# A recurrent attention and expert kernel: score additions moved to DMA, three units projected at other steps, and one VectorE instruction moved within each step

## The chip, the cores and the metric

The kernel runs on one core of one Trainium2 chip. The metric is device time in microseconds of one execution. Three executions of the kernel before took 581.18, 583.72 and 585.00 us; their median is 583.72 us.

## The reference

For 32 x 256 tokens of width 128 the function normalises each row to `xn`, computes an attention branch `s` and an expert branch, and returns `x + s * silu(expert)`.

```python
xn = _layernorm(x)
# attention: qkvw = xn @ w_qkvw, cut in 16 pieces and regrouped; head size 2, and a sequence
# of 16 after the reshape, so each score is a sum of two products (q0*k0 + q1*k1)
scores = q @ k.swapaxes(-2, -1) * scale
attn = softmax(scores)
s = (attn @ v).swapaxes(1, 2).reshape(B, S, dim) * w @ w_out
# experts: each token goes to the one of 8 experts with the largest score
feats = xn2.reshape(-1, 128)              # xn2: a layer norm inside the expert
y = xs + relu(h @ W1[e].T + b1[e]) @ W2[e].T + b2[e]
out = alpha * y + (1 - alpha) * feats     # alpha = sigmoid of the chosen expert's score
result = x + s * silu(out)
```

The attention has no large matrix product: heads have size 2, and VectorE forms the products element by element. The experts are four plain matrix stages on 72 tiles of 128 sorted tokens.

## The kernel before

**Stages.** A front normalises all 64 row tiles, transposes W1 and W2, and routes the tokens (`route_max`, `route_ahead`, `route_first`, `route_second` on VectorE, 64 indirect scatters of rows by GpSimd). Then 32 steps `n` (`NS = 32`) follow, each with one 128 x 2048 slab of scores. The expert tiles are spread over the steps by the table `FFN`, from step 2 to step 28.

**One slab.** For slab `n`, VectorE writes the first product q0*k0 (`product_a`, L1290) into the slab in EXY and the second q1*k1 (`product_b`, L1298) into the one buffer Bb. Their sum is made in one of two ways. `add_on_vector` (L1307) does it on VectorE. `add_score` (L569) does it by a DMA from GpSimd's queue that accumulates Bb into EXY; each landing adds 16 to the semaphore `added`. The slabs 0, 1 and 2 go by VectorE (`DVE_ADDS = 3`), the others by DMA. Since there is one Bb, `product_b(n)` waits until the addition of slab `n - 1` has landed. Then `halve` (L1324, four times) takes the maximum, `subtract` (L1332) subtracts it, ScalarE computes the exponential (`exp`, L742) and `exp_v(n, 0)`, `exp_v(n, 1)` (L1344) multiply it by v. TensorE sums the three slabs (`sum_parts`, L999), ScalarE copies the sums (L792), TensorE sums them again (`sum_quads`, L1011), and VectorE divides (`invert` L1352, `weigh` L1358, `result` L1369).

**One step on VectorE** (step `n`): both products of slab n+3, the halvings of slab n+2 with the division of slab n-1 set between them, `subtract` of n+2, and the two `exp_v` of slab n+1. No product is left from step 29 on.

**GpSimd's queue** is in order: 27 scatters (L550), then in each step one `add_score`, two additions of expert rows (L556), some scatters by the table `SCATTERS`, and more expert rows. An instruction that waits holds all behind it.

**ScalarE's queue** is in order too: in step `n` first `exp(n + 1)`, then the copy of the sums, the copies of q, k, v for later slabs, the expert tiles' copies, the copies of a unit's transposes, then the gates (L730, silu, in the numbers of `GATES`; a table load stands wherever the function changes between exponential and silu).

**Units.** A group of two slabs' results is a unit; 16 units are multiplied by `w_out`. The first 12 are projected four at a time. The last four go alone: `fill("one_oT")` (L870, 64 small products that transpose), a copy by ScalarE, `project_alone` (L980), which writes the PSUM tile `part_ps` that `sum_parts` also uses, and another copy (L649). Units 12, 13 and 14 are handled in steps 27, 29 and 31 (`unit_alone`), unit 15 at the end. `order(n)` says behind which expert tile of the step the projection and `sum_quads` stand. `PRODUCTS` says how many units VectorE multiplies by their gate (L1414, and L1420 for the last six) in a step.

## Time and profile before

| | |
|---|---|
| median of the three executions | 583.72 us |
| the profiled execution | 583.17 us |
| its span | 581.3 us |
| mean granted TensorE clock | 0.93 of full |
| VectorE busy | 554.1 us, 95% |
| TensorE busy | 475.7 us, 82% |
| ScalarE busy | 362.6 us, 62% |
| GpSimd busy | 313.8 us, 54% |

The span is the time from the first to the last instruction; 1.9 us of the execution lie around it. A row of a timeline gives start, duration, engine, line, operation, output and inputs, a count when several instructions are merged, and in brackets the idle time before it with what ended it. The names of engines in rows are PE (TensorE), DVE (VectorE), ACT (ScalarE), POOL (GpSimd) and SP.

### The profile page before, as it was taken

How to read it: one execution, taken by the hardware profiler on the slowest of the kernel's cores; microseconds unless marked ns; L12 is line 12 of the kernel's file. 1: busy time of each engine (PE TensorE's matmuls, PEld its weight loads, DVE VectorE, ACT ScalarE, POOL GpSimd, SP SyncE). 2: the span in 40 equal slices, each digit the busy share in tenths (PEclk: the TensorE clock that was granted, in tenths of full speed). 3: DMA queues.
4: the chain of work that ended last, by engine and by line, in shares of the span. 5: the costliest groups of instructions: out<-in, count | busy, mean ns of one | idle time of the engine just before them, and what ended most of it. 6: DMA issues, size and time to landing. Idle time of an engine off the chain costs nothing.

```text
span 581.3 us, 18906 instructions
## 1 busy us (share of the span) xinstructions
PE 475.7 (82%) x7575; PEld 362.5 (62%) x7575; DVE 554.1 (95%) x703; ACT 362.6 (62%) x860; POOL 313.8 (54%) x249
## 2 busy tenths in 40 slices
PE   1666767259899999989899989898988898989855
PEld 1445665226677767767677767676766676776534
DVE  6997999999999999999999999999999999999776
ACT  3787443434866666767766667586666575656562
POOL 4578888788788888624244252222442522545152
PEclk9898756787999999999999999999999999989786
DMA  9999925656779878676688686666776866668799
GB/s 245 293 371 323 330 99 182 151 127 144 163 153 223 181 161 172 155 147 131 136 195 181 130 176 127 122 126 123 149 154 121 173 139 129 134 134 186 212 198 209
DMA packets 88821, 101.79 MB, mean 175 GB/s; under 512 B 6624, under 2 KB 71712, under 8 KB 84896
## 3 DMA queue, kind: packets, MB, share of 16 engines
q0 software_dynamic: 22832, 46.82, 43.3%
q1 hardware_dynamic: 65808, 53.73, 33.0%
q8 instruction: 62, 1.02, 0.7%
q14 instruction: 23, 0.19, 0.1%
q10 hardware_dynamic: 96, 0.03, 0.0%
HBM read 45.87 MB, written 28.47 MB: 128 GB/s over the span
## 4 chain that ended last, share of the span: by engine, by line
DVE 47%; PE 21%; issue 15%; ACT 7%; DMA 5%; POOL 2%; SPq 1%; ACTq 0%; DVEq 0%
DVE EXY L1344 13%; DVE Bb L1298 8%; DVE EXY L1290 7%; PE part_ps L999 7%; DVE WW L1324 7%; PE bank L1024 3%; PE bank L1034 3%; DVE WW L1352 2%; DMA WW<-w_dram 2%; PE bank L870 2%; PE bank L875 1%; DMA z_dram<-EXY 1%; DVE EXY L1307 1%; DVE EXY L1149 1%; PE bank L1011 1%
## 5 line engine op out<-in xcount | busy, mean ns | idle before, releaser
L556 POOL DMA_INDIRECT z_dram<-XH x72 | 131.0, 1819 | 47.6 <-ACT XH L762 29.6
L999 PE MATMUL part_ps<-EXY,ident 32*32 32x384 f32 x4096 | 127.1, 523 | 26.5 <-DVE EXY L1344 22.3
L1344 DVE TENSOR_TENSOR EXY<-EXY,VW 128x2048 f32<-128x2048 f32 x64 | 143.6, 2284 | 2.5 <-ACT EXY L742 2.5
L550 POOL DMA_INDIRECT xs_dram<-XH,slot x64 | 109.8, 1715 | 19.5 <-issue 19.5
L999 PEld LDWEIGHTS part_ps<-EXY,ident 32*32 32x32 f32 x4096 | 70.2, 106 | 73.6 <-issue 28.8
L569 POOL DMA_DIRECT2D EXY<-Bb x29 | 27.6, 950 | 150.2 <-DVE Bb L1298 150.2
L755 ACT ACTIVATE WW<-bank,WW 128x128 f32<-128x128 f32 x288 | 82.1, 370 | 36.1 <-PE bank L1024 36.1
L1024 PE MATMUL bank<-WW 128*128 128x128 f32 x576 | 79.0, 280 | 11.1 <-ACT WW L755 7.5
L792 ACT ACTIVATE parts<-part_ps 128x1536 f32<-128x1536 f32 x32 | 46.3, 1448 | 61.9 <-PE part_ps L999 61.9
L1034 PE MATMUL bank<-WW 128*128 x576 | 82.5, 287 | 0.6 <-ACT WW L755 0.6
L1024 PEld LDWEIGHTS bank<-WW 128*128 128x128 f32 x576 | 71.7, 195 | 14.9 <-issue 10.6
L1298 DVE TENSOR_TENSOR Bb<-QK 128x2048 f32<-128x2048 f32 x32 | 73.1, 2284 | 3.3 <-DMA z_dram<-EXY 3.3
L1290 DVE TENSOR_TENSOR EXY<-QK 128x2048 f32<-128x2048 f32 x32 | 73.1, 2284 | 0.0
L1034 PEld LDWEIGHTS bank<-WW 128*128 128x128 f32 x576 | 70.6, 193 | 2.8 <-issue 0.8
L875 PEld LDWEIGHTS bank<-wq,xnT 128*128 128x128 f32 x512 | 61.8, 197 | 16.4 <-issue 11.7
L875 PE MATMUL bank<-wq,xnT 128*128 128x128 f32 x512 | 68.5, 287 | 2.0 <-ACT QK L649 0.9
L1332 DVE TENSOR_TENSOR EXY<-EXY,WW 128x2048 f32<-128x2048 f32 x30 | 68.8, 2292 | 1.0
L742 ACT ACTIVATE EXY<-EXY 128x2048 f32<-128x2048 f32 x32 | 61.2, 1913 | 12.1 <-DVE EXY L1332 12.1
L1324 DVE TENSOR_TENSOR WW<-WW 128x512 f32<-128x512 f32 (+2 forms) x90 | 40.0, 445 | 0.1
L762 ACT ACTIVATE XH<-bank,XH 128x128 f32<-128x128 f32 x72 | 27.2, 378 | 19.2 <-PE bank L1034 14.5
L1352 DVE RECIPROCAL WW<-bank 128x128 f32<-128x128 f32 x32 | 30.4, 951 | 7.4 <-PE bank L1011 7.4
L1324 DVE TENSOR_TENSOR WW<-EXY 128x1024 f32<-128x1024 f32 x30 | 36.6, 1220 | 0.0
(178 smaller groups left out, 624.9 us busy)
## 6 DMA issues: line engine op xcount, KB each, us to landing
EXY<-Bb POOLq DMA_DIRECT2D x29, 1024.0 KB, 8.2
WW<-w_dram SPq DMA_DIRECT2D x72, 258.0 KB
xs_dram<-Bb POOLq DMA_DIRECT2D x6, 780.0 KB, 9.7
XH<-xs_dram SPq DMA_DIRECT2D x72, 65.0 KB, 2.7
z_dram<-EXY SPq DMA_DIRECT2D x8, 512.0 KB, 6.6
out<-in_L_attn_x SPq DMA_DIRECT2D x8, 512.0 KB, 11.8
EXY<-in_L_attn_x SPq DMA_DIRECT2D x7, 512.0 KB, 5.3
x_bg<-in_L_attn_x SPq DMA_DIRECT2D x6, 512.0 KB
```

The lines of the kernel that those rows point to most:

```text
L550: pool.indirect_dma_start(out=xs_dram, out_offset=bass.IndirectOffsetOnAxis(ap=slot[:, t:t + 1], axis=0), in_=xhat[:, home(t), :], in_offs ...
L556: pool.indirect_dma_start(out=z_dram, in_=ysb[:, k % NYS, :], in_offset=None, out_offset=bass.IndirectOffsetOnAxis(ap=xs[:, k % NXS, D + 1 ...
L755: act.activation(hT[:, k % 2, c, :], hT_ps[:, c * P:(c + 1) * P], ACT.Relu, bias=w1slot[:, k % NW1, F + c:F + c + 1]).then_inc(h_ready, 1)
L875: ins = pe.matmul(dst[:, h * NR * C:(h + 1) * NR * C], tok[:, hh * j + h, :], wq[:, i * NR * C:(i + 1) * NR * C], start=True, stop=True)
L999: ins = pe.matmul(part_ps[cols, i, 0:3 * N], ident[rows, rows], triple(n)[rows, :, key * N:(key + 1) * N], start=(g == 0), stop=(g == H // ...
L1024: ins = pe.matmul(hT_ps[:, c * P:(c + 1) * P], w1slot[:, k % NW1, c * P:(c + 1) * P], xsT[:, k % 2, :], start=True, stop=True)
L1034: ins = pe.matmul(y_ps, hT[:, k % 2, c, :], W2s[:, bass.ds(e * F + c * P, D)], start=False, stop=(c == FC - 1))
L1290: return dve.tensor_tensor(view(triple(n)[:, e_at(n), :]), queries(QK[:, m, 0, 0, p0:p0 + HP, :]), keys(QK[:, m, 0, 1, p0:p0 + HP, :]), AL ...
L1298: dve.tensor_tensor(view(Bb[:, :]), queries(QK[:, m, 1, 0, p0:p0 + HP, :]), keys(QK[:, m, 1, 1, p0:p0 + HP, :]), ALU.mult).then_inc(prod_r ...
L1324: own.inc(dve.tensor_tensor(top[:, 0:half], src[:, 0:half], src[:, half:2 * half], ALU.max))
L1332: dve.tensor_tensor(s.rearrange("p (g n) -> p g n", g=H), s.rearrange("p (g n) -> p g n", g=H), top[:, 0:N].unsqueeze(1).broadcast_to([P, ...
L1344: ins = dve.tensor_tensor(view(triple(n)[:, ev_at(n) + d, :]), view(triple(n)[:, e_at(n), :]), keys(VW[:, m, d, 0, p0:p0 + HP, :]), ALU.mult)
```

## The change

The additions of slabs 1 and 2 go by DMA too, and are set ahead of scatters 9 and 17 of GpSimd's queue. VectorE's front is written in another order. In the steps `subtract` stands between the two `exp_v`. Units 12, 13 and 14 are handled in steps 27, 28 and 30, with the transposes behind the step's first expert tile, `sum_quads` behind the second and the projection behind the third. Two counts of gates and products go up by one.

```diff
-DVE_ADDS = 3
+DVE_ADDS = 1
+EARLY_ADDS = {9: 1, 17: 2}
+ALONE_AT = {NS - 5: FIRST_ALONE, NS - 4: FIRST_ALONE + 1, NS - 2: FIRST_ALONE + 2}
-GATES = {NS - 3: 3, NS - 2: 9, NS - 1: 2}
-PRODUCTS = {NS - 2: 2, NS - 1: 8}
+GATES = {NS - 3: 3, NS - 2: 10, NS - 1: 2}
+PRODUCTS = {NS - 2: 2, NS - 1: 9}
 def unit_alone(n):
-    return (n - 3) // 2 if n % 2 and (n - 3) // 2 >= FIRST_ALONE else None
+    return ALONE_AT.get(n)
+def alone_step(unit):
+    return min([n for n in ALONE_AT if ALONE_AT[n] == unit] + [NS - 1])
 def order(n):
-    if n == NS - 1:
+    if unit_alone(n) is not None:
         return 2, -1, 1
-    if late_uses(n) or unit_alone(n) is not None:
+    if late_uses(n):
         return 1, -1, 2
     return 0, -1, 1
...
             for t in range(SCATTER_FIRST):
+                if t in EARLY_ADDS:
+                    add_score(EARLY_ADDS[t])
                 scatter(t)
             for n in range(NS):
-                if n < NS - DVE_ADDS:
-                    add_score(n + DVE_ADDS)
+                if n + 3 < NS:
+                    add_score(n + 3)
...
-            exp(1)
             for u in range(E, 2 * E):
                 evac_w(u)
+            exp(1)
...
-                if n % 2 == 0 and unit_alone(n - 1) is not None:
+                if unit_alone(n - 1) is not None:
                     pe.wait_ge(proj_ready, unit_alone(n - 1) + 1)
...
             pe.wait_ge(route_ready, 2)
+            pe.wait_ge(w1_ready, 2)
...
+            route_max(1)
             dve.wait_ge(xhat_pool, NG)
             for n in range(NXN):
                 dve.wait_ge(xn_out[n], 16 * ((NG + NXN - 1 - n) // NXN))
-            for n in range(2):
...
+            dve.wait_ge(zeroed, 16 * (FT // FILL))
+            product_b(0, 0)
+            add_on_vector(0)
+            halve_and_subtract(0)
+            product_a(1, 1)
+            product_b(1, 1)
+            route_ahead(1)
+            exp_v(0, 0)
+            exp_v(0, 1)
             route_second()
...
-            exp_v(0, 0)
-            exp_v(0, 1)
             product_a(2, 2)
             product_b(2, 2)
-            add_on_vector(2)
+            halve_and_subtract(1)
...
                 if n + 3 < NS:
                     product_a(n + 3, (n + 3) % NQ)
+                    if n == 0:
+                        exp_v(1, 0)
+                        exp_v(1, 1)
                     product_b(n + 3, (n + 3) % NQ)
...
                     halved = halve(n + 2, SZ // 16, halved)
+                if 0 < n < NS - 1:
+                    exp_v(n + 1, 0)
+                if up:
                     subtract(n + 2, halved)
-                if n + 1 < NS:
-                    exp_v(n + 1, 0)
+                if 0 < n < NS - 1:
                     exp_v(n + 1, 1)
```

GpSimd's queue before, from the last DMA of the bias to step 2; L550 is a scatter, L569 an addition of scores:

```order
L545 DMA b2x<-EXY 1x8x128 x3
L550 DMA xs_dram<-XH,slot 9216x130 x27
L569 DMA EXY<-Bb 128x2048
L550 DMA xs_dram<-XH,slot 9216x130 x7
L569 DMA EXY<-Bb 128x2048
```

And the same piece in the changed kernel, where L559 is the scatter and L578 the addition:

```order
L554 DMA b2x<-EXY 1x8x128 x3
L559 DMA xs_dram<-XH,slot 9216x130 x9
L578 DMA EXY<-Bb 128x2048
L559 DMA xs_dram<-XH,slot 9216x130 x8
L578 DMA EXY<-Bb 128x2048
L559 DMA xs_dram<-XH,slot 9216x130 x10
L578 DMA EXY<-Bb 128x2048
```

Two additions now stand among the first 27 scatters, and ten scatters stand between the addition of slab 2 and that of slab 3.

TensorE's queue before, from `sum_parts` of step 29 to the end; L870 is the transpose of a lone unit, L980 its projection, L999 `sum_parts`, L1011 `sum_quads`:

```order
L999 MATMUL part_ps<-EXY,ident 32x384 x64
L870 MATMUL bank<-perm_q,OO 32x32 x64
L980 MATMUL part_ps<-XH,OO 128x128 x16
L1011 MATMUL bank<-parts,quad 32x384 x4
L999 MATMUL part_ps<-EXY,ident 32x384 x64
L1011 MATMUL bank<-parts,quad 32x384 x4
L999 MATMUL part_ps<-EXY,ident 32x384 x64
L870 MATMUL bank<-perm_q,OO 32x32 x64
L1011 MATMUL bank<-parts,quad 32x384 x4
L980 MATMUL part_ps<-XH,OO 128x128 x16
L870 MATMUL bank<-perm_q,OO 32x32 x64
L980 MATMUL part_ps<-XH,OO 128x128 x16
```

In the changed kernel from the projection of unit 13, at the end of step 28 (L881 transpose, L991 projection, L1010 `sum_parts`, L1022 `sum_quads`):

```order
L991 MATMUL part_ps<-XH,OO 128x128 x16
L1010 MATMUL part_ps<-EXY,ident 32x384 x64
L1022 MATMUL bank<-parts,quad 32x384 x4
L1010 MATMUL part_ps<-EXY,ident 32x384 x64
L881 MATMUL bank<-perm_q,OO 32x32 x64
L1022 MATMUL bank<-parts,quad 32x384 x4
L991 MATMUL part_ps<-XH,OO 128x128 x16
L1010 MATMUL part_ps<-EXY,ident 32x384 x64
L1022 MATMUL bank<-parts,quad 32x384 x4
L881 MATMUL bank<-perm_q,OO 32x32 x64
L991 MATMUL part_ps<-XH,OO 128x128 x16
```

Unit 13 has left step 29, unit 14 has moved from step 31 to step 30, and each projection now stands directly ahead of the next `sum_parts`.

ScalarE's queue in the changed kernel from step 29's gates to step 31's copy of the sums (L741 gates, L753 the exponential, L803 the copy of the sums, L660 the copies of unit 14):

```order
L741 ACT_TABLE_LOAD
L741 ACTIVATE WW<-WW 128x512 x3
L753 ACT_TABLE_LOAD
L753 ACTIVATE EXY<-EXY 128x2048
L803 ACTIVATE parts<-part_ps 128x1536
L660 ACTIVATE OO<-bank 128x16x8x4
L660 ACTIVATE OO<-part_ps 128x512
L741 ACT_TABLE_LOAD
L741 ACTIVATE WW<-WW 128x512
L741 ACTIVATE xnT<-xnT 128x512
L741 ACTIVATE WW<-WW 128x512 x4
L741 ACTIVATE x_bg<-x_bg 128x512 x4
```

Before, step 30 had no unit, and its gates followed the copy of the sums at once; now both copies of unit 14 stand ahead of them.

## Rows read from the trace of the kernel before

**Rows 1.** The page's part on busy time: engine, us, share, instructions.
```profile
PE 475.7 (82%) x7575; PEld 362.5 (62%) x7575; DVE 554.1 (95%) x703; ACT 362.6 (62%) x860; POOL 313.8 (54%) x249
```

**Rows 2.** Who waited for whom, VectorE, longest entry: us in total, times, longest.
```profile
DVE WW L1352 <- PE bank L1011: 7.4, 3, 4.2
```

**Rows 3.** VectorE's timeline in step 2: the last halving and the subtraction.
```profile
139.30 0.28 DVE L1324 TENSOR_TENSOR WW<-WW 128x128 f32<-128x128 f32 x1
139.62 2.29 DVE L1332 TENSOR_TENSOR EXY<-EXY,WW 128x2048 f32<-128x2048 f32 x1
```

**Rows 4.** VectorE's timeline in the front and step 1.
```profile
58.89 2.29 DVE L1298 TENSOR_TENSOR Bb<-QK 128x2048 f32<-128x2048 f32 x1 [3.27 <-DMA z_dram<-EXY]
...
63.54 0.42 DVE L1166 TENSOR_REDUCE OO<-OO 128x32 f32<-128x256 f32 x1
...
65.71 1.22 DVE L1324 TENSOR_TENSOR VW<-EXY 128x1024 f32<-128x1024 f32 x1
...
68.48 2.29 DVE L1332 TENSOR_TENSOR EXY<-EXY,VW 128x2048 f32<-128x2048 f32 x1
...
82.84 0.16 DVE L1240 TENSOR_SCALAR OO<-OO 128x8 f32<-128x8 f32 x1
...
91.44 4.48 DVE L1344 TENSOR_TENSOR EXY<-EXY,VW 128x2048 f32<-128x2048 f32 x2
...
118.68 2.29 DVE L1298 TENSOR_TENSOR Bb<-QK 128x2048 f32<-128x2048 f32 x1
```

**Rows 5.** GpSimd's timeline: scatters beside small and beside large VectorE instructions, one addition.
```profile
86.58 1.12 POOL L550 DMA_INDIRECT xs_dram<-XH,slot  x1 [0.30 <-issue]
...
94.86 1.90 POOL L550 DMA_INDIRECT xs_dram<-XH,slot  x1 [0.30 <-issue]
...
107.49 0.97 POOL L569 DMA_DIRECT2D EXY<-Bb  x1 [1.68 <-DVE Bb L1298]
```

**Rows 6.** The additions of scores (L569), from issue to landing, 29 of them.
```profile
DMA to landing us min/median/max: 7.1/8.2/10.2
```

**Rows 7.** Timelines of VectorE and ScalarE at the end of step 11.
```profile
273.72 2.29 DVE L1332 TENSOR_TENSOR EXY<-EXY,WW 128x2048 f32<-128x2048 f32 x1
276.20 4.49 DVE L1344 TENSOR_TENSOR EXY<-EXY,VW 128x2048 f32<-128x2048 f32 x2 [0.18 <-ACT EXY L742]
...
274.20 1.91 ACT L742 ACTIVATE EXY<-EXY 128x2048 f32<-128x2048 f32 x1
```

**Rows 8.** TensorE's timeline, `sum_parts` of step 23.
```profile
444.45 3.61 PE L999 MATMUL part_ps<-EXY,ident 32*32 32x384 f32 x128 [0.95 <-DVE EXY L1344]
```

**Rows 9.** TensorE's timeline from step 27 on.
```profile
507.82 3.56 PE L999 MATMUL part_ps<-EXY,ident 32*32 32x384 f32 x125
...
535.73 3.29 PE L999 MATMUL part_ps<-EXY,ident 32*32 32x384 f32 x115
...
543.85 2.09 PE L980 MATMUL part_ps<-XH,OO 32*128 32x128 f32 x32 [0.71 <-ACT OO L649]
...
557.38 4.79 PE L999 MATMUL part_ps<-EXY,ident 32*32 32x384 f32 x120 [2.34 <-DVE EXY L1344]
...
566.81 1.30 PE L1011 MATMUL bank<-parts,quad 128*32 128x384 f32 x8
```

**Rows 10.** ScalarE's timeline, steps 29 to 31: table load, gates, copy of sums.
```profile
546.62 1.28 ACT L730 ACT_TABLE_LOAD   x1
...
556.51 2.17 ACT L730 ACTIVATE WW<-WW 128x512 f32<-128x512 f32 x4
...
562.48 1.45 ACT L792 ACTIVATE parts<-part_ps 128x1536 f32<-128x1536 f32 x1 [2.24 <-PE part_ps L999]
```

**Rows 11.** VectorE's timeline, the last division and the last instruction; TensorE's last projection.
```profile
568.15 0.96 DVE L1352 RECIPROCAL WW<-bank 128x128 f32<-128x128 f32 x1 [4.23 <-PE bank L1011]
...
577.70 0.69 DVE L1420 TENSOR_TENSOR xnT<-xnT,Bb 128x512 f32<-128x512 f32 x1
...
573.82 2.06 PE L980 MATMUL part_ps<-XH,OO 32*128 32x128 f32 x32 [0.69 <-ACT OO L649]
```

More of the change, by code:

```diff
@@ L147, in ring_uses @@
         uses += step_uses(n)
-        uses += [("one_oT", unit_alone(n), 0)] if unit_alone(n) is not None else []
         for m in range(MOST):
@@ L152, in ring_uses @@
                 uses += [("y", at + m, 0)]
+            if m == 0 and unit_alone(n) is not None:
+                uses += [("one_oT", unit_alone(n), 0)]
             if m == late:
@@ L807, in _ @@
                     alone = unit_alone(n)
-                    if alone is not None:
-                        evac("one_oT", alone, 0, next_bank("one_oT", alone, 0))
                     ffn = ffn_tiles(bg, q)
@@ L813, in _ @@
                             ffn_tile(ffn[m])
+                        if m == 0 and alone is not None:
+                            evac("one_oT", alone, 0, next_bank("one_oT", alone, 0))
                         if m == late:
@@ L975, in project_alone @@
                 pe.wait_ge(proj_ready, unit)
-                pe.wait_ge(part_ready, min(2 * unit + 4, NS))
+                pe.wait_ge(part_ready, alone_step(unit) + 1)
                 for j in range(4):
@@ L1078, in _ @@
                     alone = unit_alone(n)
-                    if alone is not None:
-                        fill("one_oT", alone, 0, next_bank("one_oT", alone, 0))
                     late, sums, quads = order(n)
@@ L1085, in _ @@
                             ffn_tile(ffn[m])
+                        if m == 0 and alone is not None:
+                            fill("one_oT", alone, 0, next_bank("one_oT", alone, 0))
                         if m == late:
@@ L1370, in result, with halve_and_subtract @@
                                   VW[:, q // 2, :, 1, HP * (q % 2):HP * (q % 2) + HP, :], ALU.mult).then_inc(f_ready, 1)
-            dve.wait_ge(xhat_pool, NG)
-            for n in range(NXN):
-                dve.wait_ge(xn_out[n], 16 * ((NG + NXN - 1 - n) // NXN))
-            for n in range(2):
-                if n:
-                    product_a(n, n)
-                else:
-                    dve.wait_ge(zeroed, 16 * (FT // FILL))
-                product_b(n, n)
-                add_on_vector(n)
-                if n == 0:
-                    route_max(1)
-                else:
-                    route_ahead(1)
+            def halve_and_subtract(n):
                 halved = None
@@ L1389, in _ @@
                 subtract(n, halved)
+            route_max(1)
+            dve.wait_ge(xhat_pool, NG)
+            for n in range(NXN):
+                dve.wait_ge(xn_out[n], 16 * ((NG + NXN - 1 - n) // NXN))
+            dve.wait_ge(zeroed, 16 * (FT // FILL))
[7 more added lines that the diff above has]
+            exp_v(0, 1)
             route_second()
@@ L1394, in _ @@
             dve.tensor_tensor(w1v[:, :, F:], out_ps[:, 0:E * FC].rearrange("p (e c) -> p e c", e=E),
-                      b1T.rearrange("p (e c) -> p e c", e=E), ALU.add).then_inc(w1_ready, 1)
-            exp_v(0, 0)
-            exp_v(0, 1)
+                              b1T.rearrange("p (e c) -> p e c", e=E), ALU.add).then_inc(w1_ready, 1)
             product_a(2, 2)
             product_b(2, 2)
-            add_on_vector(2)
+            halve_and_subtract(1)
             def product(u):
```

## The prediction

> **What bounds the kernel now.** I read the page's busy times first. VectorE is busy 95% of the span [rows 1], so of the engines only it can be shortened one for one. The list of waits says how much is left there: the longest entry is the wait of `invert` for `sum_quads`, 7.4 us in three pieces [rows 2], all at the end. VectorE's timeline shows what one step is made of. A large instruction takes 2.2 us from start to start (4.48 us for two [rows 4]). The last halving starts at 139.30 and the subtraction, which needs its result, at 139.62: 0.32 us apart, for an instruction of 0.28 us [rows 3]. GpSimd's timeline has the second limit. A scatter beside small VectorE instructions takes about 1.1 us, one beside large ones 1.9 us, and 0.3 us lie between two [rows 5]: 1.4 and 2.2 us each. 2.2 us is the period of VectorE's large instructions, and this scatter (94.86 to 96.76) ends 0.8 us behind the boundary at 95.9, where the two `exp_v` of 4.48 us end [rows 4, 5]. The third limit is the expert chain (scatter, load, TensorE, ScalarE). It is never seen as a wait of more than 0.2 us until the end, but at step 11 ScalarE's exponential ends at 276.11 and `exp_v` starts at 276.20 [rows 7]: no slack at all. From `sum_parts` of step 23, which VectorE releases after 0.95 us of idling [rows 8], the chain of waits runs almost wholly over TensorE and the weights' loads.
>
> **The sum** is made against the profiled execution, 583.17 us, 0.55 below the median of 583.72.
>
> **Front, VectorE.** Two additions of a large instruction are gone. From 58.89 to 63.54 VectorE does one product and one addition, 4.65 us [rows 4], so an addition costs 2.3 and the two 4.6 us. `route_max` (63.54 to 65.71, 2.2 us) moves into the idle 3.27 us before 58.89 [rows 4] and costs nothing. The cover is a transfer of the normalised rows; were it gone, the 2.2 us would be back. So slab 4's second product, which starts at 118.68 before, is due 6.8 us earlier, at 111.9. In detail, with halvings of 2.8 us (65.71 to 68.48) and `route_second` of 8.6 us (82.84 to 91.44) [rows 4]: product 0 at 58.9, addition, halvings and subtraction to 68.5, both products of slab 1 to 72.9, `route_ahead` 0.35, two `exp_v` to 77.7, `route_second` to 86.4, both products of slab 2 to 90.9, halvings and subtraction to 95.8, product 98.0, two `exp_v` 102.4, second product of slab 3 to 104.7, halvings and subtraction 109.7, first product of slab 4 to 111.9.
>
> **Front, GpSimd.** Its queue gets two more issues of about 1.3 us (0.97 and the gap [rows 5]), and that is the smaller part. It reaches scatter 9 at about 73, as product 1 is ready. Scatters 9 to 16, mostly beside `route_second`'s small instructions, are out by 86.5. There the addition of slab 2 waits for its product until 90.9, and with it all ten scatters up to the addition of slab 3. They were issued from 86.58 on; now from 92.4. Seven of the ten run beside large instructions at 2.2 us and three beside halvings at about 1.4: some 20 us. The addition of slab 3 is issued at about 113.1, though its product is ready at 104.7. It lands 8.2 us later (7.1 to 10.2 [rows 6]), at 121.3, and slab 4's second product waits for that, as the one buffer Bb is still being read. VectorE would stand still from 111.9 to 121.4, and slab 4's product comes **2.7 us later** than before, where it was due 6.8 earlier. The queue behind it recovers: seven scatters run in the stall, and the additions of slabs 4 and 5 land before they are needed (133 for 136, 149 for 151).
>
> The Trainium skill (SBUF — State Buffer, the list of practical consequences at the page's end) says that a VectorE instruction with two SBUF inputs contends with a GpSimd instruction that reads SBUF, and infers that descriptor generation is not stalled by `tensor_tensor`. All large instructions here are that operation, and the scatter's 1.9 us against 1.1 [rows 5] speak for a stall; by the inference ten scatters would take 1.3 to 1.4 us each, and the time would be that of the second rival below.
>
> **Other edits of the front at nothing.** `exp(1)` behind the W2 copies: these end at about 89, the subtraction it needs at 95.8. TensorE's wait for `w1_ready` (86.4) is covered by the same copies. If they ended 3 us sooner the wait would cost nothing still.
>
> **Subtraction between the two `exp_v`.** The halving's successor no longer needs its result. Other instructions that need no fresh result start 0.08 us before the end of the one ahead (two of 2.28 in 4.48 [rows 4]). So 0.32 becomes 0.20: 0.12 us a step, 29 steps. The bounds are 0 and 0.12. The Trainium skill (VectorE: DVE Perf Modes, The DRAIN you can't avoid) says that a semaphore between two instructions costs nothing extra; by it this term would be 0. I take 0.12, from the rows. The price is that `exp_v(n + 1, 0)` is wanted 2.2 us earlier. At step 11 there is no slack for that [rows 7].
>
> **Adding up to step 23.** +2.7 at slab 4's product. Minus 0.12 for each of steps 1 to 5: +2.1 at slab 9's addition in step 6, from which the expert chain to step 11 is released. The exponential there ends at 276.11 + 2.1 = 278.2. Then come `exp_v`, subtraction, `exp_v`, 6.6 us, where before only 4.4 us of `exp_v` were left: the step ends at 284.8 instead of 280.6, so **+4.2**, of which 2.1 are the new stall. Eleven further steps give back 1.3: **+2.9** at `sum_parts` of step 23, and from there TensorE carries it on unchanged; VectorE's gain behind this point (0.6) is worth nothing.
>
> **The end** (in the old trace's times). `sum_quads` of step 27 comes earlier, and VectorE loses its idle 0.9 us there, but this goes into waiting for the next. TensorE does from 507.82 to the end of unit 13's projection at 545.94 the same work as now, except that `sum_parts` of step 29 (3.3) and an idle 0.7 lie in it [rows 9]: 34.1 us. To this come 0.7 for the copy of unit 12 (545.94 to 546.62, [rows 9, 10]), for which `sum_parts` of step 28 now waits with nothing between, so the projection of 13 ends at 542.7. Its copy (0.7) stands ahead of `exp(30)` (1.9 [rows 7]), so `exp_v` starts at 545.3 and the three instructions end at 551.9. The rest is one chain. `sum_parts` of step 30 takes 4.8 us, or 3.3 to 3.6 at the clock of the other rows [rows 9]; the transposes of unit 14 take 4.1 (535.73 + 3.29 to 543.14 [rows 9]), `sum_quads` 1.3, the projection 2.1: 564.2. Then on ScalarE the copy 0.7, the table load 1.28, ten gates at 0.54 [rows 10] and only then the copy of the sums of step 31, 1.45: 573.1. `sum_quads` 1.3; from the division to the end of the last projection 7.7 (568.15 to 575.88 [rows 11]); the last product and addition 1.4: 583.5, where VectorE ends at 578.4 now [rows 11], so +5.1. This takes the slow value of every TensorE piece; with the fast ones (1.5 less for `sum_parts`, 1.0 for the projection, 0.4 twice for `sum_quads`) and the transposes overlapped by 0.3 it is +1.5. I take **+3.2**, near the middle, as TensorE idles before some of them and not before others.
>
> Total: 583.2 + 2.9 + 3.2 = 589.3; I say **589**.
>
> **Rivals.** (1) *As summed*, 589, chance 0.46. (2) *GpSimd keeps pace.* If scatters take their short 1.3 us beside `tensor_tensor` too, the addition of slab 3 is issued when its product is ready, at 105, and lands at 113.2. The stall is 1.4 us instead of 9.5, and the total 581. Against it stand all scatters beside large instructions; for it, that a stalled VectorE also frees GpSimd. 0.12. (3) *The end costs nothing*: gates and copies find room, 586. 0.12. (4) *Faster*: (2) and (3) together and a step 11 without stall, 581 - 3 - 2 = 576. 0.13. (5) *Over the limit, slower.* The additions of slabs 2 and 3 share the queue of DMA engines with ten scatters and the 2 MB write of W1, which now falls at 87 to 97. At the top landing time of 10.2 us [rows 6] slab 3's addition costs 2.0 more: 591. It decides as soon as the landing takes 0.6 us more than the median. 0.17.
>
> **Numbers.** About 1% (5.8 us) is what a measurement of this kernel can tell from no change. The limits are 577.9 and 589.6. Case 1 lies at the upper limit and is split in halves. Faster 0.13, within 1% 0.23 + 0.12 + 0.12 = 0.47, slower 0.23 + 0.17 = 0.40. The range 577.5 to 593.5 reaches from most of case 4 to case 1 with both the slow end (+1.9) and the slow landing (+2.0).
>
> **What would show it.** A wait of VectorE for the accumulating DMA at the second product of slab 4, 9 to 10 us long, with the addition of slab 3 issued at about 113; under 3 us means rival 2. The addition of slab 2 waiting 4 us for its product. A halving and the next large instruction 0.20 apart. A wait of about 2.7 us for ScalarE's exponential at the end of step 11, and none of note between. At the end, ten gates directly ahead of the last copy of the sums, and the last product later than now by 4 to 8 us. It is wrong altogether if slab 4's product starts before 115.

## The result, and the profile after

The changed kernel takes **590.19 us** (median of nine runs, 583.42 to 593.56), the kernel before 583.48 in nine runs beside it. The ratio is **1.0088, 95% interval 1.0059 to 1.0116**: 0.9% slower, by the bound of 1% within what counts as no change, though the interval leaves out equality. That ratio compares fast executions alone, so it leaves out two of the nine, 592.54 and 593.56 us, which lie more than 1.5% above the fastest; the two medians stand at 1.0115. A second set on another occasion gave 590.97 against 582.63, a ratio of 1.0139 (1.0122 to 1.0156). These two intervals do not overlap, so the loss of the change is known as "5 to 8 us" and no closer (by the medians 6.7 and 8.3). The forecast was 589, within 577.5 to 593.5.

One warning for the reading. The profiled execution of the changed kernel took 583.42 us and was the fastest of its nine runs, 6.8 under their median. What it shows of the front and the steps is typical. What it shows of the end is luck, and the profile of the second set, called *again* below (590.85 us), must be read beside it.

The page of the changed kernel, its part on busy time (engine, us, share of the span, instructions), answers to [rows 1]:

```profile
PE 467.9 (80%) x7575; PEld 357.5 (61%) x7575; DVE 547.2 (94%) x701; ACT 362.6 (62%) x860; POOL 311.2 (54%) x251
```

VectorE works 6.9 us less than before, in two instructions fewer: the two additions are 4.6 of it. The rest is the swap, whose independent instructions overlap a little more (without it, in *nosub* below, VectorE is busy 549.8 us). GpSimd issues two more. Where the saving went is in the list of who waited for whom, VectorE of the changed kernel (us in total, times, longest), beside [rows 2]:

```profile
DVE Bb L1310 <- DMA EXY<-Bb: 8.1, 1, 8.1
...
DVE EXY L1356 <- issue: 4.3, 2, 2.7
DVE EXY L1356 <- ACT EXY L753: 2.6, 1, 2.6
```

The first entry did not exist: one wait of 8.1 us for the accumulating DMA. It stands at slab 4's second product (VectorE's timeline: start us, duration, engine, line, operation, and in brackets the idle time before and what ended it):

```profile
110.01 2.28 DVE L1302 TENSOR_TENSOR EXY<-QK 128x2048 f32<-128x2048 f32 x1
120.38 2.29 DVE L1310 TENSOR_TENSOR Bb<-QK 128x2048 f32<-128x2048 f32 x1 [8.09 <-DMA EXY<-Bb]
```

Before, this product started at 118.68 with no wait [rows 4]. From slab 0's first product to this one, 4.6 us of VectorE's work and 2.4 us of its wait for the transfer (3.27 before, 0.91 now) went, and 8.1 us of waiting came: 1.1 us more. The other 0.6 of the 1.7 us by which the product is later is the head of this execution, all that lies ahead of slab 0's first product, which starts at 53.96 instead of 53.34. Heads differ by up to 3 us between the executions here.

GpSimd's timeline of the changed kernel says why the addition of slab 3 (L578) is late; L559 is the scatter. It answers to [rows 5]:

```profile
75.01 4.05 POOL L559 DMA_INDIRECT xs_dram<-XH,slot  x1 [0.30 <-issue]
79.37 0.96 POOL L559 DMA_INDIRECT xs_dram<-XH,slot  x1 [0.30 <-issue]
...
87.24 2.65 POOL L559 DMA_INDIRECT xs_dram<-XH,slot  x1 [0.30 <-issue]
91.57 0.95 POOL L578 DMA_DIRECT2D EXY<-Bb  x1 [1.67 <-DVE Bb L1310]
92.82 1.19 POOL L559 DMA_INDIRECT xs_dram<-XH,slot  x1 [0.30 <-issue]
94.31 2.76 POOL L559 DMA_INDIRECT xs_dram<-XH,slot  x1 [0.30 <-issue]
97.37 1.90 POOL L559 DMA_INDIRECT xs_dram<-XH,slot  x1 [0.30 <-issue]
...
111.22 1.90 POOL L559 DMA_INDIRECT xs_dram<-XH,slot  x1 [0.30 <-issue]
113.11 0.99 POOL L578 DMA_DIRECT2D EXY<-Bb  x1
...
115.71 0.96 POOL L559 DMA_INDIRECT xs_dram<-XH,slot  x1 [0.30 <-issue]
```

The addition of slab 2 (91.57) waits only 1.67 us for its product. Behind it ten scatters take from 92.82 to 113.12, 20.3 us, and the addition of slab 3 has no wait at all: its product had been ready for some 8 us. While VectorE stands still (from 112.3 on) the scatters last 0.96 us instead of 1.90 (row of 115.71). Beside the short halvings they are as short (0.96 at 106.18), so it is the large instructions that lengthen them.

The swap is seen in every step, in VectorE's timeline of step 2 beside [rows 3]:

```profile
140.88 0.29 DVE L1336 TENSOR_TENSOR WW<-WW 128x128 f32<-128x128 f32 x1
141.08 2.29 DVE L1356 TENSOR_TENSOR EXY<-EXY,VW 128x2048 f32<-128x2048 f32 x1
```

0.20 us from start to start, where it was 0.32. Its price is at the end of step 11, beside [rows 7]:

```profile
273.86 0.29 DVE L1336 TENSOR_TENSOR WW<-WW 128x128 f32<-128x128 f32 x1
276.84 2.29 DVE L1356 TENSOR_TENSOR EXY<-EXY,VW 128x2048 f32<-128x2048 f32 x1 [2.69 <-issue]
279.05 2.29 DVE L1344 TENSOR_TENSOR EXY<-EXY,WW 128x2048 f32<-128x2048 f32 x1
...
274.84 1.91 ACT L753 ACTIVATE EXY<-EXY 128x2048 f32<-128x2048 f32 x1
```

The exponential ends at 276.75 and `exp_v` starts at 276.84. "issue" is all that the bracket says, but the two times show whom it waited for. The subtraction, which before ran in this time, comes after it.

Five marks of each execution tell where the time lies (us of its own trace):

| | slab 0 | slab 4's product | `sum_parts` 23 | VectorE's last end | span |
|---|---|---|---|---|---|
| before | 53.34 | 118.68 | 444.45 | 578.39 | 581.3 |
| changed, profiled | 53.96 | 120.38 | 445.92 | 576.04 | 581.5 |
| *again* | 56.31 | 122.01 | 447.66 | 584.09 | 588.9 |

Up to `sum_parts` of step 23 the changed kernel is 1.5 us behind (*again* 3.2), of which the heads are 0.6 and 3.0: the front and 22 swapped steps cost 0.9 and 0.2 us there. From there to VectorE's last instruction before takes 133.9 us, the changed kernel 130.1 in its best execution and 136.4 in a usual one. From VectorE's end to the end of the span it is 2.9 us before, and 5.5 and 4.8 after.

### The profile page after: what moved, and what is told of

It is laid out like the page before. It is cut to its first block, busy times and chain, and to the rows that moved or that the text cites. A ratio compares the mean times of both kernels' runs of the same rounds, so it can differ in the third digit from the quotient of the medians.

```text
span 581.5 us, 18904 instructions
## 1 busy us (share of the span) xinstructions
PE 467.9 (80%) x7575; PEld 357.5 (61%) x7575; DVE 547.2 (94%) x701; ACT 362.6 (62%) x860; POOL 311.2 (54%) x251
## 4 chain that ended last, share of the span: by engine, by line
DVE 46%; PE 20%; issue 13%; ACT 7%; DMA 7%; POOL 5%; SPq 2%; ACTq 0%; DVEq 0%
DVE EXY L1356 9%; DVE Bb L1310 7%; DVE EXY L1344 7%; DVE EXY L1302 7%; DVE WW L1336 6%; PE part_ps L1010 6%; POOL xs_dram L559 4%; PE bank L1035 3%; PE bank L1045 3%; DVE WW L1364 3%; DMA WW<-w_dram 2%; PE bank L886 1%; DMA z_dram<-EXY 1%; SPq L416 1%; DMA EXY<-Bb 1%
## 5 line engine op out<-in xcount | busy, mean ns | idle before, releaser
L1356 DVE TENSOR_TENSOR EXY<-EXY,VW 128x2048 f32<-128x2048 f32 x64 | 145.9, 2283 | 6.9 <-issue 4.3
L1010 PE MATMUL part_ps<-EXY,ident 32*32 32x384 f32 x4096 | 123.0, 506 | 16.2 <-DVE EXY L1356 7.9
L578 POOL DMA_DIRECT2D EXY<-Bb x31 | 29.5, 952 | 164.3 <-DVE Bb L1310 164.3
L559 POOL DMA_INDIRECT xs_dram<-XH,slot x64 | 106.3, 1662 | 19.5 <-issue 19.5
L1010 PEld LDWEIGHTS part_ps<-EXY,ident 32*32 32x32 f32 x4096 | 68.9, 104 | 59.3 <-issue 24.6
L886 PEld LDWEIGHTS bank<-wq,xnT 128*128 128x128 f32 x512 | 63.6, 202 | 22.5 <-issue 11.4
L886 PE MATMUL bank<-wq,xnT 128*128 128x128 f32 x512 | 70.3, 292 | 8.4 <-ACT QK L660 7.1
L803 ACT ACTIVATE parts<-part_ps 128x1536 f32<-128x1536 f32 x32 | 46.3, 1446 | 42.4 <-PE part_ps L1010 42.4
L753 ACT ACTIVATE EXY<-EXY 128x2048 f32<-128x2048 f32 x32 | 61.3, 1914 | 18.0 <-DVE EXY L1344 17.9
L1022 PE MATMUL bank<-parts,quad 128*32 128x384 f32 x256 | 27.9, 509 | 22.2 <-DVE OO L1381 17.9
```

The source lines that it names most:

```text
L559: pool.indirect_dma_start(out=xs_dram, out_offset=bass.IndirectOffsetOnAxis(ap=slot[:, t:t + 1], axis=0), in_=xhat[:, home(t), :], in_offs ...
L886: ins = pe.matmul(dst[:, h * NR * C:(h + 1) * NR * C], tok[:, hh * j + h, :], wq[:, i * NR * C:(i + 1) * NR * C], start=True, stop=True)
L1010: ins = pe.matmul(part_ps[cols, i, 0:3 * N], ident[rows, rows], triple(n)[rows, :, key * N:(key + 1) * N], start=(g == 0), stop=(g == H // ...
L1356: ins = dve.tensor_tensor(view(triple(n)[:, ev_at(n) + d, :]), view(triple(n)[:, e_at(n), :]), keys(VW[:, m, d, 0, p0:p0 + HP, :]), ALU.mult)
```

## The experiments

Names: **front** is the order of the first slabs and the early additions, **swap** the subtraction between the two `exp_v`, **end** the places of the lone units, gates and products. Ratios are to the kernel before on the same chip. Differences in us are the ratio less 1, times 583. *late20*, *nosub* and *oldtail* were measured in the same set as *again*, and are compared with it. Against the first set of the changed kernel (1.0088) each difference would be 3 us smaller.

**again.** The changed kernel itself, to have a second sample and a profile.

> The changed kernel unchanged, once more, since its nine executions spread from 583.4 to 593.6 us and the profiled one (583.4) was the fastest of them. Theory E (the end): the spread is made behind step 27, by the TensorE clock and by the issue gaps inside the lone units' transposes; a profile of an execution of 588 to 591 us then shows the old times up to step 26 and the loss behind it. Rival F (the front): the spread is in the landing of the addition of slab 3, 7.3 us in the fast profile and up to 10.2 elsewhere, and the whole loss stands at slab 4's second product. Median expected 589 to 591.

Measured: 590.97 us, ratio 1.0139 (1.0122 to 1.0156). The front's wait is the same in both profiles, 8.04 us here, so the difference between these two executions isn't from there. The end is different. TensorE's timeline of *again*, from step 27 on (L881 are the transposes of a lone unit, L991 its projection, L1022 `sum_quads`):

```profile
516.54 1.20 PE L881 MATMUL bank<-perm_q,OO 32*32 32x32 f32 x67
...
519.65 1.12 PE L881 MATMUL bank<-perm_q,OO 32*32 32x32 f32 x61 [1.90 <-issue]
```

and its busy time by stretch (window, length, busy time of PE, PEld, DVE, ACT, POOL, granted clock, DMA share, GB/s):

```profile
518.00:526.00 8.00, 6.35 (x87) 4.94 (x87) 8.00 (x5) 2.27 (x7) 2.60 (x1) 0.57 0.47 85
```

In the middle of the 128 transposes TensorE runs nothing for 1.9 us, with "issue" as the releaser. The granted clock from 518 to 526, from within the gap on, is 0.57, mostly the lower of the two levels. In the profiled execution of the changed kernel the same 128 transposes take 2.16 us without a gap, and that stretch is at 1.00:

```profile
518.00:526.00 8.00, 7.19 (x172) 5.32 (x179) 8.00 (x6) 4.85 (x11) 1.35 (x2) 1.00 0.35 75
```

The projection behind them starts at 528.21 in *again* and at 521.24 there, 7.0 us apart, of which 2.9 stood already at `sum_parts` of step 27 (510.54 and 507.67). The kernel before has these gaps too (1.41, 1.82, 2.51 and 0.64 us in its four batches), and so has every kernel of this study, 0.2 to 3.7 us in two to four batches.

The traces say more of them. Their place in the program is fixed, and only whether a gap occurs and how long it lasts varies: in the kernels with unit 14 in step 30, behind the 67th transpose of unit 12, the 84th of unit 13 and the 126th of unit 14; with the old end behind the 90th, 40th and 117th, and the 76th of unit 15. Every kernel's page has this line on a DMA queue (queue, kind, packets, MB, share):

```profile
q8 instruction: 62, 1.02, 0.7%
```

These are 62 transfers of 16 KB. In the 14 profiles there are 42 gaps in the transposes, and each ends 1.1 to 1.6 us after one of these transfers does. In *again* that transfer runs from 517.29 to 518.26 and the transposes go on at 519.65. In the profiled execution of the changed kernel the same one ran from 511.28 to 512.77, ahead of the batch (513.95), and there is no gap. By their times, then, TensorE waits in these gaps for its next block of instructions; what makes the transfer start early or late isn't shown.

**late20.** The addition of slab 2 moved behind three more scatters.

```diff
-EARLY_ADDS = {9: 1, 17: 2}
+EARLY_ADDS = {9: 1, 20: 2}
```

> The changed kernel with the addition of slab 2 set ahead of scatter 20 in place of 17, nothing else. GpSimd waited 4 us for slab 2's product there; now three scatters go out in that wait, and seven instead of ten stand between the additions of slabs 2 and 3. If GpSimd's queue makes the stall at slab 4's product (8.1 us in the changed kernel's trace), slab 3's addition is issued at about 107 instead of 113.1, the stall falls to 2 or 3 us and the kernel gains 5 to 6 us, a ratio to the kernel before of 0.997 to 1.002. If the stall is only covered by something later (the expert chain to step 11), the stall shrinks and the time stays within 1 us of the changed kernel's.

Measured: 586.46 us, ratio 1.0067 (1.0045 to 1.0089), 4.2 us less than *again*. This is less than the 5 to 6 us expected, and the ratio lies above the expected 1.002. The additions are issued at 94.94 and 108.93 (in the changed kernel 91.57 and 113.11), and VectorE's wait shrinks:

```profile
116.09 2.29 DVE L1310 TENSOR_TENSOR Bb<-QK 128x2048 f32<-128x2048 f32 x1 [3.27 <-DMA EXY<-Bb]
```

So the stall is set by how many scatters stand between the two additions in GpSimd's one queue, seven instead of ten. This product is 5.9 us earlier than in *again*, of which 1.0 is the head's. Of the other 4.9, 4.2 arrived at the end: a new wait of 1.24 us for the exponential in step 9 took some (the one in step 11, 2.50, was there before, 2.67).

**nosub.** The changed kernel without the swap.

```diff
-                if 0 < n < NS - 1:
-                    exp_v(n + 1, 0)
                 if up:
                     subtract(n + 2, halved)
                 if 0 < n < NS - 1:
+                    exp_v(n + 1, 0)
                     exp_v(n + 1, 1)
```

> The changed kernel with the subtraction ahead of both exp_v again. By my sum the move is a draw: it gives 0.125 us in each step, but costs a stall of 2.7 us at the end of step 11. So here the step takes 14.88 us instead of 14.76, the stall of step 11 is gone, and the time stays within 1 us of the changed kernel's. If the 0.125 us of every step counted in full, it would be 3.5 us slower; if the stall alone counted, 2.5 us faster.

Measured: 586.87 us, ratio 1.0068 (1.0049 to 1.0088), 4.1 us less than *again*. Against *again* the expected draw fails; against the first set (1.0088) it would hold. VectorE's timelines at the end of step 28, first of *again*, then of *nosub*:

```profile
529.25 0.28 DVE L1336 TENSOR_TENSOR WW<-WW 128x128 f32<-128x128 f32 x1
531.88 2.29 DVE L1356 TENSOR_TENSOR EXY<-EXY,VW 128x2048 f32<-128x2048 f32 x1 [2.35 <-ACT EXY L753]
534.09 2.28 DVE L1344 TENSOR_TENSOR EXY<-EXY,WW 128x2048 f32<-128x2048 f32 x1
...
545.53 2.29 DVE L1356 TENSOR_TENSOR EXY<-EXY,VW 128x2048 f32<-128x2048 f32 x1 [1.98 <-issue]
```

```profile
528.80 0.28 DVE L1336 TENSOR_TENSOR WW<-WW 128x128 f32<-128x128 f32 x1
529.11 2.29 DVE L1344 TENSOR_TENSOR EXY<-EXY,WW 128x2048 f32<-128x2048 f32 x1
531.32 4.48 DVE L1356 TENSOR_TENSOR EXY<-EXY,VW 128x2048 f32<-128x2048 f32 x2
```

With the subtraction first, VectorE has 2.2 us of work while the exponential finishes. With the swap it waits 2.35 us in step 28 and 1.98 us in step 29, and does the subtraction afterwards, ahead of the second `exp_v` that `sum_parts` needs. This is what happened at step 11, twice more. The two profiles show where the waits lie, but not what they cost: *nosub*'s was the longest of its six executions (589.80 us, median 586.87), and from slab 0 to VectorE's last end it takes 527.9 us as *again* does (527.8), with a wait of 4.64 us for `sum_quads` in place of one of 1.12.

**oldtail.** The changed kernel with the end as before: the tables `ALONE_AT`, `GATES` and `PRODUCTS`, the function `order` and the places of `one_oT` set back (the waits of `project_alone` follow `ALONE_AT`).

> The changed kernel with the lone units, gates and products placed as before (units 12, 13, 14 in steps 27, 29, 31). My sum gave the new placing +3.2 us, so this should be 3 us faster than the changed kernel; the fast profile of the changed kernel shows its VectorE ending 2.4 us earlier than before from a later start, which would make the new placing worth some 4 us, and this kernel that much slower.

Measured: 584.35 us, ratio 1.0042 (1.002 to 1.0063), 5.7 us less than *again*. Of the two expectations the sum's has the sign (3 us faster); the one read from the fastest profile, 4 us slower, falls.

So three edits taken out of *again* each give 4 to 6 us, while *again* lies only 8 us over before. They can't add. The kernels below take single parts and pairs.

**swaponly.** The kernel before with the swap alone.

> The kernel before with one edit, the subtraction between the two exp_v of each step. By the prediction's step for the swap: eleven steps give back 1.3 us, step 11 stalls VectorE for about 2 us (its exponential, released by VectorE itself, comes 0.6 to 0.7 earlier too), so +1.5 at the end of step 11 and 0 at step 23: within 1 us of before, 582 to 584. Rival (the swap costs in the end as well, since the last steps' exp_v is wanted 2.2 us earlier and the subtraction, which releases the next exponential, comes 2.2 us later, as nosub's 4.1 us less than again suggests): 586 to 587, and the waits for ScalarE or TensorE behind step 27 are 3 to 4 us more in sum than before's.

Measured: 583.82 us, ratio 1.0008 (0.9981 to 1.0035). Step 11 waits 2.50 us, the rest gives it back: the step for the swap holds, and its rival (586 to 587) falls where the old end is kept.

**tailonly.** The kernel before with the new end alone.

> The kernel before with one part, the new places of the three lone units, of the gates and of the late products. The prediction's sum for the end: +3.2 over before (+1.5 to +5.1). Rival (the chain of the end also takes in an issue gap of TensorE of 1.5 to 3 us and the half clock behind it, as again's profile shows against the fastest profile of after; oldtail was 6.6 us faster than again): +6 to +7, 589. If the loss is only there in company of the other two parts (the front's late stall or the swap), under +1.

Measured: 585.28 us, ratio 1.0033 (1.0003 to 1.0063), +1.9 us. The +6 to +7 of the rival falls; +1.9 lies near the lower edge of the sum's +1.5 to +5.1, and "under +1" isn't excluded (the interval is +0.2 to +3.7). In the profiled execution (587.23 us, 2 above its median) all that is lost lies behind VectorE's last end. It ends at 578.13, before at 578.39, but the span at 585.4 instead of 581.3. Ahead of it, unit 14's batch in step 30 has a gap that lies in the chain of waits which ends last (L878 are the transposes):

```profile
551.60 2.05 PE L878 MATMUL bank<-perm_q,OO 32*32 32x32 f32 x126
556.95 0.24 PE L878 MATMUL bank<-perm_q,OO 32*32 32x32 f32 x2 [3.30 <-issue]
```

SyncE's issue of the last store, here and in the kernel before:

```profile
578.16 1.25 SPq L488 DMA_DIRECT2D out<-xnT  x1
```

```profile
578.42 0.37 SPq L480 DMA_DIRECT2D out<-xnT  x1
```

From VectorE's end to the end of the span it is 4.7 to 7.3 us in the seven profiles with the new end, and 2.7 to 3.3 in the seven others (the seventh being *unit14late*, below). GpSimd's timeline shows what else runs there, its last stores of `out`, first *tailonly*, then the kernel before:

```profile
561.51 1.28 POOL L571 DMA_DIRECT2D out<-XH  x1 [7.91 <-DVE XH L1422]
563.65 9.13 POOL L571 DMA_DIRECT2D out<-XH  x7 [0.86 <-DVE XH L1422]
```

```profile
560.01 10.44 POOL L563 DMA_DIRECT2D out<-XH  x8 [6.79 <-DVE XH L1414]
```

Their issue ends 2.3 us later, and their source is VectorE's products with the gates, which wait 1.45 us for the gates behind unit 14's copies (L738). In the seven profiles with the new end this wait is 1.2 to 2.1 us, the last transfer of GpSimd's queue ends 0.3 to 3.1 us behind VectorE's last instruction, and SyncE's last store lands 4.3 to 6.1 us after its issue. In the seven others the wait is missing, GpSimd's transfers end 1.2 to 3.1 us ahead of VectorE's end, and the last store lands after 2.3 to 2.8 us.

**frontonly.** The changed kernel without the swap and with the old end.

> The changed kernel without the swap and with the old end: the front's edits alone. By the prediction's sum for the front (+2.7 at slab 4's product, and as measured in the profile of after +1.7), carried unchanged to the end: 584.5 to 585.5. If the parts' measured differences to again simply add (4.1 for the swap, 6.6 for the end): 590.97 - 10.7 = 580.3, that is 2 us faster than before. A stall of VectorE of about 8 us for the accumulating DMA at slab 4's second product in both cases.

Measured: 583.84 us, ratio 1.0009 (0.9982 to 1.0037), +0.5 us, with the stall of 8.11 us. The interval, -1.1 to +2.2 us, leaves out the 580.3 of simple adding and takes in nearly all of the sum's 584.5 to 585.5, though the middle lies below it.

**swaptail.** The kernel before with the swap and the new end.

> The kernel before with the swap and the new places of the lone units, without the front's edits. The parts alone measured +0.6 (swap) and +2.0 (end) over before. Theory S (the swap takes away the slack of the exponential: wherever ScalarE's exponential ends less than 2.2 us ahead of exp_v, VectorE now waits instead of subtracting; in again this happened in steps 11, 28 and 29, 2.67, 2.35 and 1.98 us, and the new end makes two of the three): +5 to +6.5 over before, 588 to 589.5, with waits of exp_v in steps 28 and 29 of about 2 us each. Rival A (the parts simply add): +2.6, 585.9. Rival F (the excess needs the front's late start): the same +2.6.

Measured: 588.06 us, ratio 1.0076 (1.005 to 1.0101), +4.4 us; the parts alone add to +2.4. The waits of `exp_v` are 2.68 us in step 11, 1.98 in step 29 and none in step 28. This is less than theory S asks (+5 to +6.5) and more than the +2.6 of its rivals, which the interval (+2.9 to +5.9) just leaves out. But the parts have intervals of their own (about 1.7 us each way), so the excess of 2 us is a hint and no more. Where it lies isn't shown either: in the profiled execution (585.78 us, 2.3 under its median) the wait of `exp_v` in step 30 is 0.92 us instead of *tailonly*'s 3.43, and VectorE ends at the same time (578.14 and 578.13).

**swap26.** The changed kernel with the swap up to step 26 only.

```diff
+                between = n < NS - 5
+                if up and not between:
+                    subtract(n + 2, halved)
                 if 0 < n < NS - 1:
                     exp_v(n + 1, 0)
-                if up:
+                if up and between:
                     subtract(n + 2, halved)
```

> The changed kernel with the subtraction between the two exp_v up to step 26 only, ahead of both from step 27 on. Theory S: the waits of exp_v in steps 28 and 29 go (the subtraction lies in them again), and the time falls by what nosub gained, 3.5 to 4.5 us under the changed kernel, ratio to before 1.004 to 1.008. Rival G (the swap costs through step 11 and the phase of all steps; the end has nothing to do with it): under 1 us gained, ratio 1.010 to 1.014.

Measured: 587.57 us, ratio 1.0073 (1.0053 to 1.0094). This is *nosub*'s ratio (1.0068): 26 steps of swap with the stall of step 11 (2.67 us) cost nothing that can be measured. So what the swap costs is made in steps 27 to 29. The late waits of `exp_v` in steps 28 and 29 are gone from the profile. How much it costs hangs on the changed kernel's ratio, 3.8 us by that of *again* and 0.9 by the first set's; only by the former does G's "under 1 us gained" fall.

**unit14late.** The changed kernel with lone unit 14 back in step 31.

```diff
-ALONE_AT = {NS - 5: FIRST_ALONE, NS - 4: FIRST_ALONE + 1, NS - 2: FIRST_ALONE + 2}
+ALONE_AT = {NS - 5: FIRST_ALONE, NS - 4: FIRST_ALONE + 1, NS - 1: FIRST_ALONE + 2}
```

> The changed kernel with lone unit 14 back in step 31 (unit 13 stays in step 28). By the prediction's chain for the end, unit 14's transposes (4.1), the copy ahead of the last sums (0.7) and the projection (1.2 to 2.1) lie between sum_parts of step 30 and of step 31, on the path. Out of there they stand in step 31 instead, between the copy of the last sums and sum_quads, where half of them lies beside ScalarE's gates: 2 to 4 us faster than the changed kernel. Rival (the path of the end is the exponential of steps 29 to 31 and not TensorE): no difference, or slower by up to 2 us, since the transposes then come after the last copy.

Measured: 588.11 us, ratio 1.0078 (1.0051 to 1.0105). Against the changed kernel that is 0.6 to 3.6 us less, by which of its two ratios is taken, and so inconclusive on the expectation. One thing is clear in its profile: from VectorE's end (581.95) to the span's (584.7) it is 2.75 us, as with the old end. The wait for the gates is gone too, and GpSimd's last transfer ends 2.6 us ahead of VectorE's end. So it is the place of unit 14 that lengthens the last stores.

**best3.** *late20* with the old end and without the swap.

> Late addition of slab 2 (before scatter 20), no swap, old end. The front's stall falls to about 3.3 us (as in late20), so slab 4's second product comes 3.0 to 3.5 us earlier than in the kernel before; if VectorE carries this to the end, 579.5, faster than both kernels. If TensorE and the weights' loads set the pace from step 23 on, the gain is eaten there as waits for sum_quads and for the exponential: 581 to 583. If the differences to again add: 590.97 - 4.5 - 4.1 - 6.6 = 575.8.

Measured: 581.19 us, ratio **0.9967** (0.9938 to 0.9996), 1.9 us faster than before. Slab 4's product starts at 116.34, 2.3 earlier than before, and 3.7 earlier without the heads. The time is that of the second case (581 to 583, the gain eaten behind step 23). The profile speaks for it too, though it was the longest of its twelve executions (585.18 us): the waits for `sum_quads` are 3.63, 2.54 and 4.46 us, before 0.91, 2.23 and 4.23.

**bestswap.** *best3* with the swap where the exponential leaves room for it.

```diff
...
+                between = n < NS - 5 and n != 11
...
```

> best3 (late addition of slab 2, old end) with the swap in the steps 1 to 26 except 11. Each such step gives VectorE 0.125 us, 25 of them 3.1 us. If VectorE carries them to the end: best3 - 3, ratio to before about 0.992. If TensorE and the weights' loads set the pace from step 23 on: nothing, the same as best3 (0.9967), with longer waits for sum_quads behind step 27; if a new stall of the exponential at step 12 or another takes their place, the trace shows it there.

Measured: 578.67 us, ratio **0.9933** (0.9909 to 0.9956), 3.9 us faster than before and 9 to 12 us under the changed kernel. The interval overlaps *best3*'s (0.9938 to 0.9956), so the gain over it, 2.0 us in the mean, isn't beyond doubt; it is two thirds of the 3.1 that 25 swapped steps give VectorE. VectorE's waits for exponentials up to step 26 (VectorE's timeline):

```profile
240.90 2.29 DVE L1355 TENSOR_TENSOR EXY<-EXY,VW 128x2048 f32<-128x2048 f32 x1 [1.22 <-issue]
...
273.00 4.50 DVE L1355 TENSOR_TENSOR EXY<-EXY,VW 128x2048 f32<-128x2048 f32 x2 [0.16 <-ACT EXY L752]
```

At 273.00 the two `exp_v` of step 11 stand together again and wait 0.16 us. A small wait (1.22) came in step 9. *late20*, with the same front and the swap, has it too, and *best3*, without the swap there, has not.

The parts in one table, as measured over before, in us (half an interval is about 1.5):

| | without new end | with new end |
|---|---|---|
| neither | 0 | +1.9 |
| front | +0.5 | +4.0 |
| swap | +0.5 | +4.4 |
| front and swap | +2.4 | +5.1 and +8.1 |

The three parts alone add to +2.9, give or take about 3. The +8.1 of *again* lies clear of this, the +5.1 of the first set does not.

## Why the prediction was right, and where it was not

**Front, VectorE: right.** Forecast was 6.8 us earlier; measured, from slab 0 on, are 7.0 (it would have started at 112.3; the wait ended at 120.38). `route_max` fitted into the wait for the transfer (0.91 us of it are left at 59.31).

**Front, GpSimd: right in its sum, with one step missed inside.** Forecast was the addition of slab 3 at 113.1, ten scatters in some 20 us, and slab 4's product at 121.4; measured are 113.11, 20.3 and 120.38. The stall is 8.1 us instead of 9.5, as the landing took 7.3 us and not 8.2, and the head was 0.6 later. The step that failed is "the addition of slab 2 waiting 4 us for its product": it waited 1.67. Two of the eight scatters ahead of it took 4.05 and 2.65 us, where about 1.1 was reckoned, so they were out at 89.9 instead of 86.5. As product 2 set the issue, nothing followed from it. That 113.1 was met to the hundredth is luck: this head was 0.6 later.

An inference spoke against this step. The Trainium skill (SBUF — State Buffer, the list of practical consequences) infers that GpSimd's descriptor generation is not stalled by `tensor_tensor`. The scatters here take 1.90 us beside VectorE's large `tensor_tensor` and 0.96 in the stall without any, in one queue and within 5 us of each other, so the short issue beside `tensor_tensor` that the prediction drew from the inference does not come. Whether it is the making of descriptors that waits isn't shown: a scatter also reads its row numbers (`slot`) from SBUF, and of such a reader the same list says that it contends with an instruction of two SBUF inputs. The rival that was built on the short issue ("GpSimd keeps pace", 581) falls.

**Up to step 23: near together, not resolved in its parts.** +2.9 was forecast for front and swap. *oldtail*, which has just these two, measured +2.4 (1.2 to 3.7) in the whole time. Of the front's own +2.7 the front alone shows +0.5 (-1.1 to +2.2); the quicker landing accounts for about 1 us, and the rest lies within the interval. The profiles of the changed kernel and of *again* have only 0.9 and 0.2 us at `sum_parts` of step 23 without their heads, so this term was too large there.

**The swap up to step 23: right.** 0.12 us a step forecast, 0.125 measured (step period 14.76 after 14.885); a stall of 2.1 to 2.7 at step 11 forecast, 2.69 measured. The Trainium skill (VectorE: DVE Perf Modes, The DRAIN you can't avoid) says that in a chain of eight `tensor_copy` a semaphore behind each costs nothing extra. The case here is another: one instruction is put between two that depend on each other. Here the instruction that needs its predecessor's result starts 0.32 us behind that one's start and the one that doesn't 0.20, so the gain was there to take. *swaponly* (+0.5, -1.1 to +2.0) and *swap26* agree with gain and stall cancelling.

**The end: near in size, mis-sized in its parts.** +3.2 was forecast for the new end together with the swap, of which 2.2 was the subtraction ahead of `sum_parts` of step 30 ("the three instructions end at 551.9"), so 1.0 for the end without it. Measured are +1.9 (*tailonly*) and +4.4 (*swaptail*). Three things were wrong in the sum. The stores behind the last product take 2 to 4 us longer when unit 14 is in step 30; I had carried the time behind VectorE's end over unchanged. The transposes of unit 14 were put at 4.1 us. That was unit 13's batch in the kernel before, with its gap of 1.82 us, which I had not seen as a gap; a batch without one takes 2.0 to 2.3. In step 30 the gap was there in all seven profiles, 1.4 to 3.3 us long, and the batch took 4.4 to 6.1. And I kept the swap's stall to step 29, with VectorE's idle 0.9 us of step 28 "going into waiting for the next". In *again* step 28 waits as well, behind the gap in the transposes of unit 12, the projection, its copy and the exponential. That the total of 6.1 lies between the measured 5.1 and 8.1 is in part luck: the parts alone add to +2.9, and what they make together over that was in no term.

**The median against the sum.** 589 forecast; 590.19 and 590.97 measured. Rival 5, the slow landing (591), would have given the same time, but the landing was faster than the median, not slower, so it isn't what happened. Of the marks named in advance, the stall at slab 4 (8.1 us where 9 to 10 was named), the addition at 113, the 0.20 us, the wait in step 11 and the ten gates ahead of the last sums came; the 4 us wait of slab 2's addition did not. "The last product later by 4 to 8 us" holds in *again* (5.7) and fails in the profiled execution of the changed kernel (2.3 earlier), whose end was the shortest.

**Open.** Why a block of instructions comes late in one execution and in time in another isn't known, and no kernel here changed it. The gap in unit 12's batch and the low clock with it account for 4.1 of the 5.2 us that the two profiles of the changed kernel drift apart between `sum_parts` of step 27 and VectorE's end, but this is read from two profiles, not tested. That the last stores are slow because GpSimd's still run beside them fits all 14 profiles; no kernel moved those stores alone. Why the three parts cost more together than alone is argued from the late waits and not shown: no profile of a typical execution separates it. Of the difference between the two sets of the changed kernel (1.0088 and 1.0139) a part is the choice of executions (1.0115 by medians); the rest is not explained.

## What to carry to other kernels

An operation that is moved from a busy engine to a DMA is paid for by its place in the issuing queue. Count what stands between two such issues, at the rate that it has beside the busy engine; three scatters fewer between them took some 4.7 us off the stall and were worth 2.4 us (*best3* against *frontonly*) to 4.2 us (*late20* against *again*). An independent instruction ahead of one that waits is slack, and a reordering that gains 0.12 us a step should be made only in steps where the awaited result is early: done everywhere it cost 0.5 us alone and up to 4 in company of the others, done selectively it gained some 2. And parts that measure +0.5, +0.5 and +1.9 alone made +5 to +8 together. Slack that one takes and the next one needs would do this; here it is the likely reason, not a shown one.

## What the runs showed of the hardware

TensorE's issue gaps were not expected to matter. In the bursts of 128 small transposes they are 0.2 to 3.7 us long, stand at fixed places of the program, and each of the 42 ends 1.1 to 1.6 us after a 16 KB transfer of the instruction queue. With one of them went a stretch at a granted clock of 0.57 where the execution without it had 1.00. The same code took between 583.4 and 593.6 us. A profile that happens to be the fastest run then shows an end 6 us shorter than the other profile of the same kernel, so for a stage like this two profiles are the least that can be read.
